# Output projection of the loop with wo as the stationary operand, its result scaled by ScalarE and transposed back, under new step orders

## Chip, cores and metric

One core of a Trainium2 chip. The metric is the device time of one launch in microseconds; the kernel before takes 1048.63 us (median of three runs, 1048.63 to 1048.99).

## The reference

32 items, each with x of 100 x 256 and a context of 361 x 256; 16 heads of 64.

```python
Qh = jnp.einsum('btd,hdk->bhtk', Q, WQ)          # Q = layernorm(x)
Kh = jnp.einsum('btd,hdk->bhtk', K, WK)          # K = V = context
Vh = jnp.einsum('btd,hdv->bhtv', V, WV)
logits = jnp.einsum('bhtk,bhsk->bhts', Qh, Kh) / jnp.sqrt(dk)
attn = jax.nn.softmax(logits + mask * -1000000000.0, axis=-1)
Ah = jnp.einsum('bhts,bhsv->bhtv', attn, Vh)
A = jnp.transpose(Ah, (0, 2, 1, 3)).reshape(Ah.shape[0], Ah.shape[2], -1)
x = x + A @ WO                                   # the projection that is changed
x = x + ffn(layernorm(x))                        # 8-bit fake-quantized, 256 -> 1024 -> 256
```

## The kernel before

Each float32 product is made from three float16 products (high x high, low x high, high x low). After a first stage that makes all queries, a loop handles the items one by one, software-pipelined: a turn does steps of item b and of the next ones. On TensorE a turn has eight key projections (K, 362 columns), six value projections (V, 512 columns), eight pairs of score products (QP, 64-row operands), sixteen products with v (PV, 65 columns), a float32 transpose for the context's scale (CT), and the output projection in two halves (WO) of 12 products each, with attT (128 x 100) loaded as weights and wo (256 columns) moving. K, V and WO take two PSUM banks in turn, and each waits until ScalarE and VectorE have read its bank. VectorE adds each half of WO, times the item's scale out_s, to x. The order of the steps on each engine is fixed by the number that each step has in a table: steps run by number modulo 16, counted from 10, and a low number belongs to a later item. The attention is normalized (NORM), split in two parts (AH on ScalarE, AL on GpSimd) and transposed by two DMAs (AD) into attT. The last item has its own lists of steps, and the feed-forward network follows.

Of the kernel before, what the change touches and what calls it, by code (L numbers as in the profile page):

```python
# [15 lines left out]
F32 = mybir.dt.float32  # L16
# [72 lines left out]
def at(**times):  # L89
# [5 lines left out]
    K=(-4.663, -4.662, -4.044, -3.204, -0.118, 3.617, 5.381, 7.212),  # L95
    V=(-1.994, -1.687, 2.259, 3.715, 7.498, 9.763),
    QP=(-3.626, -3.625, -1.277, -1.276, 3.714, 3.716, 10.034, 10.035),
    PV=(5.422, 7.872, 8.554, 9.892, 10.987, 11.197, 11.407, 11.438, 11.738, 11.892, 13.032, 13.931, 14.722,
        15.545, 17.127, 17.603),
    WO=(21.804, 22.073),  # L100
    CT=(-17.279,))
ACT_STEPS = at(
    K=(-4.216, -3.657, -2.821, -1.327, 3.993, 5.693, 6.045, 7.638),
    V=(0.873, 2.351, 4.587, 5.952, 8.468, 9.799),
    EXP=(-2.297, -0.88, -0.647, 3.478, 4.175, 4.256, 5.767, 6.126, 6.141, 6.889, 8.346, 8.439, 10.716, 11.643,
        12.183, 12.803),
    HA=(-0.825, 3.192, 3.838, 4.57, 6.032, 6.532, 7.599, 9.116, 11.135, 12.025, 13.29),
    AH=(11.13, 16.48, 19.229, 21.667),
    YN=(25.76,),
    MG=(-3.333,),  # L110
    C=(-5.862, -5.853),
    Q=(-5.553, -1.309))
DVE_STEPS = at(
    K=(-5.615, -5.351, -3.23, -0.901, 1.751, 3.113, 4.495, 8.306),
    V=(0.275, 0.496, 2.997, 3.958, 8.768, 9.242),
    WO=(21.857, 22.257),
    MAX=(-3.882, -3.059, -1.231, -0.693, 0.796, 0.988, 2.059, 3.647, 3.801, 4.992, 5.456, 6.523, 9.212, 9.329,
        9.674, 10.424),
    HV=(0.546, 3.738, 6.169, 8.513, 10.482),
    NORM=(9.188, 11.389, 15.791, 17.789),  # L120
    CMAX=(-16.754,),
    CRED=(-15.205,),
    SCALE=(-11.519,),
    LN=(22.935, 23.603, 25.262, 25.558))
SP_STEPS = at(
    DT=(-1.359, 1.676, 2.409, 3.851, 6.037, 7.821, 12.765, 12.997),
    AD=(16.275, 16.719),
    CTX=(-21.874,),
    OUT=(23.248,),
    X=(7.673,))  # L130
POOL_STEPS = at(
    LO=(-1.494, 0.913, 1.642, 2.414, 2.753, 4.811, 6.596, 8.018, 8.18, 8.932, 9.666, 9.739, 11.403, 11.514,
        11.95, 12.74),
    AL=(12.242, 15.918, 18.272, 18.716),
    C=(-5.637, -5.592),
    Q=(-5.115, -0.324),
    RSTD=(25.387,),
    CS=(-8.551,),
    M=(17.325,))
JOBS = {step: t for step, t in PE_STEPS.items() if step[0] in ("K", "V", "WO")}  # L140


def turn(events, part):

    ahead = lambda t: int(t < CUT) + int(t < CUT - H)
    steps = sorted((t + H * ahead(t), kind, n, ahead(t)) for (kind, n), t in events.items())
    assert all(CUT <= t < CUT + H for t, *_ in steps)
    if part == "first" and events in (ACT_STEPS, POOL_STEPS):  # L150
        assert sorted([s[1] for s in steps if s[3]][EARLY]) == ["C", "C", "Q"]
    keep = {"first": (1, 2), "whole": (0, 1, 2), "last": (0,)}[part]
    return [(kind, n, later) for _, kind, n, later in steps if later in keep]


EARLY, LATER = slice(0, 3), slice(3, None)
# [16 lines left out]
def order(events, part, last):  # L173

    return [(kind, n, 0) for kind, n in last] if part == "last" else turn(events, part)
# [7 lines left out]
def build(nc, x, ctxT, mask, wq, wk, wv, wo, w1T, b1, w2T, b2, out):  # L183
# [113 lines left out]
    w2r = place("w2r", [P, NF, D], F32, at=w2r_at)  # L297

# [63 lines left out]
    s_wp, s_x1 = sem("s_wp"), sem("s_x1")  # L362
# [54 lines left out]
    def bank_of(part):  # L417

        order = [(kind, n) for kind, n, _ in turn(JOBS, part)]
        assert part == "last" or len(order) % 2 == 0  # L420
        return {key: proj[g % 2] for g, key in enumerate(order)}
# [77 lines left out]
    def _(sp):  # L499
# [27 lines left out]
        def sp_turn(b, part, steps=slice(None), dummy=False):  # L527
            for kind, n, later in order(SP_STEPS, part, LAST_SP)[steps]:
                a = b + later
                if kind == "DT":  # L530
                    at = 2 * n % RT
                    wait_alone(sp, s_lo, H * a + 2 * n + 2)
                    wait_alone(sp, s_pv, H * a + 2 * n + 2 - RT)
                    sp.dma_start_transpose(pT[:, at:at + 2, :, 0:TR], hl[0:TR, at:at + 2, :, :]).then_inc(s_dt[at // 2], 16)
                elif kind == "AD":
                    wait_alone(sp, s_al, NG * a + 2 * n + 2)
                    wait_alone(sp, s_wp, 2 * a + n - 1)
                    sp.dma_start_transpose(attT[:, 2 * n:2 * n + 2, :, :], ahl[0:TR, 2 * n:2 * n + 2, :, :]).then_inc(s_ad[n], 16)
                elif kind == "OUT":
                    wait_alone(sp, s_x1, 2 * a + 2)  # L540
                    sp.dma_start(out[a], x1_slot(a)).then_inc(s_xo, 16)
                elif kind == "CTX":
                    wait_alone(sp, s_c, KD * a)
                    sp.dma_start(ctx_raw[:, :, :], ctxT[0 if dummy else a].rearrange("(c p) s -> p c s", p=P)).then_inc(s_ctx, 16)
                elif kind == "X":
                    wait_alone(sp, s_x1, 2 * a - 1)
# [3 lines left out]
        sp_turn(-1, "first", slice(0, 1))  # L550
        phase1_over(sp)
        wait_alone(sp, s_zero, PADS + 4)
        sp_turn(-1, "first", slice(1, None))
# [16 lines left out]
    def _(pool):  # L570
# [39 lines left out]
        def pool_turn(b, part, steps=slice(None)):  # L610
            for kind, n, later in order(POOL_STEPS, part, LAST_POOL)[steps]:
# [3 lines left out]
                elif kind == "M":  # L615
                    wait_alone(pool, s_x1, 2 * a)
# [50 lines left out]
        pool_turn(-1, "first", EARLY)  # L667
# [7 lines left out]
        pool_turn(-1, "first", LATER)  # L675
        with pool.Fori(0, B - 1) as b:
            pool_turn(b, "whole")
        pool_turn(B - 1, "last")
# [51 lines left out]
    def _(act):  # L730
# [63 lines left out]
        start(act, (s_kh, s_vh, s_ah, s_exp, s_ha, s_yn, s_ch, s_qh))  # L794

        def act_turn(b, part, steps=slice(None)):
            banks = bank_of(part)
            for kind, n, later in order(ACT_STEPS, part, LAST_ACT)[steps]:
                a, ps = b + later, banks.get((kind, n))
# [19 lines left out]
                elif kind == "AH":  # L819
                    wait(act, s_nrm, NG * a + n + 1)  # L820
                    wait(act, s_wp, 2 * a + n // 2 - 1)
# [33 lines left out]
        act_turn(-1, "first", EARLY)  # L855
# [52 lines left out]
    def _(dve):  # L908
# [408 lines left out]
    def _(pe):  # L1317
        start(pe, (s_kp, s_vp, s_wp, s_qk, s_pv, s_ct))
# [94 lines left out]
        def bank_read(kind, n, a):  # L1413
# [3 lines left out]
            elif kind == "V":  # L1417
                wait(pe, s_v, 2 * ST * a + n + 1)
            else:
                wait(pe, s_x1, 2 * a + n + 1)  # L1420

        def pe_turn(b, part):
            jobs, banks = turn(JOBS, part), bank_of(part)

            before = [(kind, n, later - 1) for kind, n, later in turn(JOBS, "whole")[-2:]]
            for kind, n, later in order(PE_STEPS, part, LAST_PE):
# [44 lines left out]
                elif kind == "QP":  # L1471
# [5 lines left out]
                    wait(pe, s_max, H * a + 2 * n - 2)  # L1477
                    rows = [slice(h * DK, (h + 1) * DK) for h in range(2)]
# [39 lines left out]
                elif kind == "AT":  # L1518
# [135 lines left out]
```

## Time and profile before

| | before |
|---|---|
| time, median of 3 | 1048.63 us |
| span of the profiled execution | 1046.4 us |
| TensorE busy | 1017.4 us (97%) |
| VectorE / ScalarE / GpSimd busy | 918.9 / 868.2 / 786.3 us |
| mean granted clock of TensorE | 0.995 |
| chain that ended last, by engine | PE 92%, DVE 5% |
| 534 to 880 us (346 us): PE / DVE / ACT / POOL busy | 346.00 / 309.90 / 301.12 / 280.24 us |
| the same stretch: granted clock | 1.00 |
| one turn of the loop (a QP step at 503.49 us to the same at 530.57 us) | 27.08 us |
| attT<-ahl, a DMA transpose, issue to landing | 2.9 us |
| ahl<-att: ScalarE / GpSimd | 0.41 / 0.67 us |
| q_all<-front,out_s,q_all on VectorE (the two halves of WO) | 483 ns each |

PE is TensorE, DVE VectorE, ACT ScalarE, POOL GpSimd. The profiled execution spans 1046.4 us beside the timed 1048.63. Matmuls overlap in the pipeline, so the duration of one (273 ns for 256 columns) is longer than its share of the time; what one costs is read from the distance of the starts.

### The profile page before, as it was taken

To read this page: it belongs to the slowest core of one execution; us is meant where nothing else is said; L and a number is where in the kernel's file an instruction comes from. 1 tells how busy PE (TensorE), PEld (TensorE's weight loads), DVE (VectorE), ACT (ScalarE), POOL (GpSimd) and SP (SyncE) were. 2 spreads that over 40 slices of the span, in tenths; PEclk is the share of its full clock that TensorE was granted. 3 is DMA by queue.
4 is the path that set the end of the run, shared out by engine and by line. 5 is a ranking of instruction groups with operands and counts; after the bars stand their busy time and mean duration, and the time that the engine had idled before them with its cause. 6 is when DMAs were issued, how large, how long until landed. Compare 5 with 4: busy or idle time off the path is not lost.

```text
span 1046.4 us, 38342 instructions
## 1 busy us (share of the span) xinstructions
PE 1017.4 (97%) x10877; PEld 653.0 (62%) x10877; DVE 918.9 (88%) x2748; ACT 868.2 (83%) x1828; POOL 786.3 (75%) x1118
## 2 busy tenths in 40 slices
PE   8999999999999999999999999999999999998858
PEld 6664666666666666666666666666666666666327
DVE  7877888888889888888888888888898988886998
ACT  5755888888888888888888888888888888885976
POOL 3356888888888888888888888888888888884880
PEclk9999999999999999999999999999999999999989
DMA  8502676767766677776776766667667666663303
GB/s 246 147 1 55 132 142 137 141 138 143 145 137 138 138 144 145 145 142 137 142 141 137 142 132 142 138 139 141 137 138 143 137 140 139 138 141 77 119 0 127
DMA packets 436830, 137.12 MB, mean 131 GB/s; under 512 B 409058, under 2 KB 435782, under 8 KB 436806
## 3 DMA queue, kind: packets, MB, share of 16 engines
q1 hardware_dynamic: 436806, 136.82, 63.0%
q8 instruction: 13, 0.21, 0.1%
q14 instruction: 11, 0.09, 0.0%
HBM read 28.60 MB, written 6.55 MB: 34 GB/s over the span
## 4 chain that ended last, share of the span: by engine, by line
PE 92%; DVE 5%; issue 1%; ACT 1%; POOL 0%; DVEq 0%; ACTq 0%; POOLq 0%
PE front L384 18%; PE front L386 17%; PE front L385 17%; PE back L1503 14%; PE front L1481 7%; PE tp L1481 6%; PE front L1449 2%; PE front L1450 2%; PE front L1455 2%; DVE hrange L1256 1%; PE front L1620 1%; DVE hrange L1257 1%; PE back L384 1%; PE back L386 1%; PE back L385 1%
## 5 line engine op out<-in xcount | busy, mean ns | idle before, releaser
L635 POOL TENSOR_TENSOR hl<-prob,hl 100x361 f16<-100x361 f32 x511 | 431.4, 853 | 123.7 <-ACT hl L808 75.0
L802 ACT ACTIVATE prob<-prob,nmax 100x361 f32<-100x361 f32 x512 | 291.0, 587 | 8.0 <-DVE nmax L1068 8.0
L1503 PEld LDWEIGHTS back<-v,pT 128*128 128x128 f16 (+1 forms) x4608 | 174.2, 97 | 49.9 <-issue 9.6
L1503 PE MATMUL back<-v,pT 128*128 128x65 f16 (+1 forms) x4608 | 188.3, 193 | 0.0
L808 ACT ACTIVATE hl<-prob 100x361 f16<-100x361 f32 x352 | 176.0, 500 | 4.5
L812 ACT ACTIVATE k_h<-front 128x362 f16<-128x362 f32 x256 | 119.8, 468 | 63.1 <-PE front L386 60.1
L1135 DVE SCALAR_TENSOR_TENSOR k_l<-front,k_h 128x362 f16<-128x362 f32 x256 | 136.4, 533 | 22.6 <-ACT k_h L812 19.5
L1068 DVE CUSTOM_DVE_ANT_0 prob<-tp,mask_g,ngain 100x361 f32<-100x361 f32 x256 | 150.2, 587 | 0.6 <-POOL hl L635 0.6
L1068 DVE CUSTOM_DVE_ANT_0 prob<-front,mask_g,ngain 100x361 f32<-100x361 f32 x256 | 148.4, 589 | 2.5 <-PE front L1481 1.6
L384 PE MATMUL front<-wv_h,ctx_h 128*128 128x512 f16 (+1 forms) x384 | 147.2, 383 | 1.2 <-DVE k_l L1135 1.1
L386 PE MATMUL front<-wv_h,ctx_l 128*128 128x512 f16 (+1 forms) x384 | 145.5, 379 | 0.0
L385 PE MATMUL front<-wv_l,ctx_h 128*128 128x512 f16 (+1 forms) x384 | 145.5, 379 | 0.0
L816 ACT ACTIVATE v<-front 128x512 f16<-128x512 f32 (+1 forms) x192 | 114.2, 595 | 37.0 <-PE front L386 33.1
L1141 DVE SCALAR_TENSOR_TENSOR v<-front,v 128x512 f16<-128x512 f32 (+1 forms) x192 | 129.7, 689 | 15.4 <-ACT v L816 13.5
L384 PE MATMUL front<-ctx_h,wk_h 128*128 128x362 f16 x384 | 122.7, 319 | 1.2 <-DVE k_l L1135 1.1
L386 PE MATMUL front<-ctx_h,wk_l 128*128 128x362 f16 x384 | 121.3, 316 | 0.0
L385 PE MATMUL front<-ctx_l,wk_h 128*128 128x362 f16 x384 | 121.0, 315 | 0.0
L1075 DVE TENSOR_SCALAR_CACHE_REDUCE hl<-prob 100x361 f16<-100x361 f32 x160 | 84.6, 529 | 22.4 <-PE back L1503 22.1
L639 POOL TENSOR_TENSOR ahl<-att,ahl 100x256 f16<-100x256 f32 x127 | 85.3, 672 | 18.4 <-ACT ahl L822 18.3
L384 PE MATMUL front<-wo_h,attT 128*100 128x256 f16 x256 | 70.3, 275 | 1.3 <-ACT attT L832 0.7
L386 PE MATMUL front<-wo_h,attT 128*100 128x256 f16 x256 | 69.8, 273 | 0.0
L385 PE MATMUL front<-wo_l,attT 128*100 128x256 f16 x256 | 69.8, 273 | 0.0
(236 smaller groups left out, 2116.2 us busy)
## 6 DMA issues: line engine op xcount, KB each, us to landing
ctx_raw<-ctxT SPq DMA_DIRECT2D x33, 361.0 KB, 3.1
pT<-hl SPq DMA_TRANSPOSE x254, 3.5
xs<-x SPq DMA_DIRECT2D x8, 400.0 KB
q_all<-x SPq DMA_DIRECT2D x32, 100.0 KB
out<-q_all SPq DMA_DIRECT2D x32, 100.0 KB
xb<-out SPq DMA_DIRECT2D x5, 640.0 KB, 8.3
out<-xb SPq DMA_DIRECT2D x25, 128.0 KB, 1.8
q_all<-wq SPq DMA_DIRECT2D x2, 512.0 KB, 5.5
```

Source lines behind the costliest of these rows:

```text
L384: eng.matmul(dst, lh, rh, start=first, stop=False)
L385: eng.matmul(dst, lh, rl, start=False, stop=False)
L386: return eng.matmul(dst, ll, rh, start=False, stop=final)
L635: pool.tensor_tensor(hl[0:T, n % RT, 1, 0:S], prob[0:T, n % RP, 0:S], hl[0:T, n % RT, 0, 0:S], ALU.subtract).then_inc(s_lo, 1)
L802: act.activation(prob[0:T, n % RP, 0:S], prob[0:T, n % RP, 0:S], ACT.Exp, bias=nmax[0:T, n:n + 1], scale=-1.0).then_inc(s_exp, 1)
L808: act.activation(hl[0:T, h % RT, 0, 0:S], prob[0:T, h % RP, 0:S], ACT.Copy).then_inc(s_ha, 1)
L812: act.activation(k_h[:, n % 4, :], ps[:, 0:SE], ACT.Copy, scale=KS).then_inc(s_kh, 1)
L1068: dve.tensor_tensor_reduce(prob[0:T, n % RP, 0:S], ring[n % RP][0:T, 0:S], mask_g[0:T, 0:S], ngain[0:T, 0:1], 3.0e38, ALU.add, ALU.min, nm ...
L1135: dve.scalar_tensor_tensor(out=k_l[:, n % 4, :], in0=ps[:, 0:SE], scalar=KS, in1=k_h[:, n % 4, :], op0=ALU.mult, op1=ALU.subtract).then_in ...
L1141: dve.scalar_tensor_tensor(out=v[:, 1], in0=ps[0:rows_of(n), :].rearrange("p (h d) -> p h d", h=HT), scalar=VS, in1=v[:, 0], op0=ALU.mult, ...
L1481: ins = pe.matmul(ring[(2 * n + h) % RP][:, 0:SE], qs[rows[h], n, :], ks[rows[h], n % 4, :], start=t == 0, stop=t == 2)
L1503: ins = pe.matmul(obank[j % 2][:, n % GH * DV:(n % GH + 1) * DV], pT[0:r, n % RT, part_ * ST + st, :], v2[half][0:r, st, v, n % HT, :], st ...
```

## The change

In the loop, wo becomes the stationary operand: for each half of the 256 outputs, eight 128 x 128 blocks of wo, in three float16 products each, with 100 columns of attT moving. That makes 48 products of 100 columns for 24 of 256, all in one bank, and the result lies transposed. A new step WC on ScalarE scales it into oT (128 x 200, float32). A new step XT on TensorE transposes it back with two float32 transposes, and VectorE adds it to x once. The last item keeps the old form. WO waits for both DMAs (AD) at its start. All five tables of steps have new numbers, and the turns of B - 2 stand outside the loops of VectorE, ScalarE and GpSimd. The QP pairs (2, 3) have no other step between them now; before, V 3 (3.715) stood between 3.714 and 3.716. In the order of TensorE, steps PV 0 to 2 now stand between WO and XT.

```diff
 PE_STEPS = at(
-    K=(-4.663, -4.662, -4.044, -3.204, -0.118, 3.617, 5.381, 7.212),
-    V=(-1.994, -1.687, 2.259, 3.715, 7.498, 9.763),
-    QP=(-3.626, -3.625, -1.277, -1.276, 3.714, 3.716, 10.034, 10.035),
-    PV=(5.422, 7.872, 8.554, 9.892, 10.987, 11.197, 11.407, 11.438, 11.738, 11.892, 13.032, 13.931, 14.722,
-        15.545, 17.127, 17.603),
-    WO=(21.804, 22.073),
-    CT=(-17.279,))
+    K=(-4.444, -4.443, -2.222, -1.333, 1.778, 4.444, 5.333, 8.444),
+    V=(-0.889, 0.444, 3.556, 4.889, 9.333, 9.778),
+    QP=(-1.778, -1.777, 4, 4.001, 5.778, 5.779, 10.222, 10.223),
+    PV=(6.667, 7.111, 7.556, 8.889, 10.667, 11.111, 12, 12.444, 12.889, 13.333, 15.556, 16, 16.889, 17.333,
+        18.667, 19.111),
+    WO=(22.222,),
+    XT=(24,),
+    CT=(-13.778,))
...
 ACT_STEPS = at(
-    K=(-4.216, -3.657, -2.821, -1.327, 3.993, 5.693, 6.045, 7.638),
-    V=(0.873, 2.351, 4.587, 5.952, 8.468, 9.799),
-    AH=(11.13, 16.48, 19.229, 21.667),
+    K=(-5.231, -4.615, -3.385, -2.462, 0.615, 2.769, 4.308, 7.385),
+    V=(-1.538, 0, 1.538, 3.692, 8.615, 9.231),
+    AH=(15.077, 15.692, 17.231, 17.846),
+    WC=(22.154,))
...
 DVE_STEPS = at(
-    K=(-5.615, -5.351, -3.23, -0.901, 1.751, 3.113, 4.495, 8.306),
-    WO=(21.857, 22.257),
-    MAX=(-3.882, -3.059, -1.231, -0.693, 0.796, 0.988, 2.059, 3.647, 3.801, 4.992, 5.456, 6.523, 9.212, 9.329,
-        9.674, 10.424),
-    NORM=(9.188, 11.389, 15.791, 17.789),
+    K=(-6.17, -5.489, -4.809, -3.447, -0.383, 1.319, 3.021, 5.745),
+    WO=(21.064,),
+    MAX=(-4.128, -3.787, -2.426, -2.085, 0.298, 0.979, 1.66, 2, 3.362, 4.043, 4.723, 5.404, 7.787, 8.468, 9.489, 10.17),
+    NORM=(6.766, 11.532, 14.596, 15.277),
...
 SP_STEPS = at(
-    AD=(16.275, 16.719),
+    AD=(14.308, 16.769),
...
 POOL_STEPS = at(
-    AL=(12.242, 15.918, 18.272, 18.716),
...
-    M=(17.325,))
-JOBS = {step: t for step, t in PE_STEPS.items() if step[0] in ("K", "V", "WO")}
...
+    AL=(13.852, 14.444, 16.222, 17.407),
...
+    M=(13.259,))
+JOBS = {step: t for step, t in PE_STEPS.items() if step[0] in ("K", "V", "WO", "XT")}
...
-    keep = {"first": (1, 2), "whole": (0, 1, 2), "last": (0,)}[part]
-    return [(kind, n, later) for _, kind, n, later in steps if later in keep]
...
+    keep = {"first": (1, 2), "whole": (0, 1, 2), "closing": (0, 1, 2), "last": (0,)}[part]
+    before = [(kind, n, 1) for _, kind, n, later in steps if later == 2 and kind not in DONE and part == "first"]
+    return before + [(kind, n, later) for _, kind, n, later in steps
+                     if later in keep and not (part == "closing" and later == 2 and kind not in DONE)]
...
-                    wait_alone(sp, s_wp, 2 * a + n - 1)
+                    wait_alone(sp, s_wp, a)
...
-                    wait_alone(pool, s_x1, 2 * a)
+                    wait_alone(pool, s_oc, a)
...
-        with pool.Fori(0, B - 1) as b:
+        with pool.Fori(0, B - 2) as b:
             pool_turn(b, "whole")
+        pool_turn(B - 2, "closing")
         pool_turn(B - 1, "last")
...
                     wait(act, s_nrm, NG * a + n + 1)
-                    wait(act, s_wp, 2 * a + n // 2 - 1)
+                    wait(act, s_wp, a)
                     act.activation(ahl[0:T, n, 0, :], att[0:T, n % 2, :], ACT.Copy).then_inc(s_ah, 1)
...
+                elif kind == "WC":
+                    wait(act, s_wp, a + 1)
+                    wait(act, s_iv, a + 1)
+                    wait(act, s_xt1, a)
+                    act.activation(oT[:, :, :], ps[:, 0:KD * T].rearrange("p (k t) -> p k t", k=KD), ACT.Identity,
+                                   scale=out_s[:, 0:1]).then_inc(s_oc, 1)
...
                 elif kind == "WO":
-                    wait(dve, s_wp, 2 * a + n + 1)
                     if n == 0:
                         dve.wait_ge(s_xr, 16 * (a + 1))
                     else:
-                        wait(dve, s_x1, 2 * a + 1)
-                    if n == 0:
-                        wait(dve, s_iv, a + 1)
-                    dve.scalar_tensor_tensor(out=x1_slot(a), in0=ps[0:T, 0:D], scalar=out_s[0:T, 0:1], in1=x1_slot(a),
-                                             op0=ALU.mult, op1=ALU.add).then_inc(s_x1, 1)
+                        wait(dve, s_x1, a + 1)
+                    if part != "last":
+                        wait(dve, s_xt1, a + 1)
+                        dve.tensor_tensor(x1_slot(a), ps[0:T, 0:D], x1_slot(a), ALU.add).then_inc(s_x1, 1)
+                    else:
+                        wait(dve, s_wp, a + n + 1)
+                        if n == 0:
+                            wait(dve, s_iv, a + 1)
+                        dve.scalar_tensor_tensor(out=x1_slot(a), in0=ps[0:T, 0:D], scalar=out_s[0:T, 0:1],
+                                                 in1=x1_slot(a), op0=ALU.mult, op1=ALU.add).then_inc(s_x1, 1)
                 elif kind == "LN":
...
+            elif kind == "WO":
+                wait(pe, s_oc, a + 1)
             else:
-                wait(pe, s_x1, 2 * a + n + 1)
+                wait(pe, s_x1, a + 1)
...
+                    if n == CTJ + 2:
+                        wait(pe, s_cr, a + 2)
...
+                elif kind == "XT":
+                    wait(pe, s_oc, a + 1)
+                    for d in range(KD):
+                        ins = pe.transpose(ps[0:T, d * P:(d + 1) * P], oT[:, d, :], ident[:, :])
+                    ins.then_inc(s_xt1, 1)
                 elif kind == "WO":
                     if part != "last":
-                        pe.wait_ge(s_ad[n], 16 * (a + 1))
-                    else:
-                        pe.wait_ge((s_aca, s_acd)[n], 2)
+                        for m in range(2):
+                            pe.wait_ge(s_ad[m], 16 * (a + 1))
+                        for d in range(KD):
+                            ds = slice(d * P, (d + 1) * P)
+                            for m in range(NM):
+                                ins = split3(pe, ps[:, d * T:(d + 1) * T], (wo_h[:, m, ds], wo_l[:, m, ds]),
+                                             (attT[:, m // 2, m % 2, 0:T], attT[:, m // 2, 2 + m % 2, 0:T]),
+                                             m == 0, m == NM - 1)
+                        ins.then_inc(s_wp, 1)
+                        continue
+                    pe.wait_ge((s_aca, s_acd)[n], 2)
                     for m in range(4 * n, 4 * n + 4):
                         ins = split3(pe, ps[0:T, 0:D], (attT[:, m // 2, m % 2, 0:T], attT[:, m // 2, 2 + m % 2, 0:T]),
                                      (wo_h[:, m, :], wo_l[:, m, :]), m == 4 * n, m == 4 * n + 3)
```

## Rows read from the trace of the kernel before

**Rows 1.** Timeline of TensorE: start us, us, engine, line, operation, out<-in, count.

```profile
507.23 0.29 PE L384 MATMUL front<-wo_h,attT 128*100 128x256 f16 x1
...
509.87 0.32 PE L384 MATMUL front<-ctx_h,wk_h 128*128 128x362 f16 x1
...
517.75 1.27 PE L1503 MATMUL back<-v,pT 128*128 128x65 f16 x36
518.86 0.32 PE L384 MATMUL front<-ctx_h,wk_h 128*128 128x362 f16 x1
...
524.97 0.27 PE L1348 MATMUL front<-ident,cmax 128*128 128x128 f32 x1
525.08 0.43 PE L1503 MATMUL back<-v,pT 128*128 128x65 f16 x9
```

**Rows 2.** Timeline of TensorE, the end of a score pair.

```profile
503.81 0.32 PE L1481 MATMUL front<-k_h,q_l 64*128 64x362 f16 x2
504.06 0.39 PE L384 MATMUL front<-wv_h,ctx_h 128*128 128x512 f16 x1
```

More of the change, by code:

```diff
@@ L94 @@
 PE_STEPS = at(
-    K=(-4.663, -4.662, -4.044, -3.204, -0.118, 3.617, 5.381, 7.212),
-    V=(-1.994, -1.687, 2.259, 3.715, 7.498, 9.763),
-    QP=(-3.626, -3.625, -1.277, -1.276, 3.714, 3.716, 10.034, 10.035),
-    PV=(5.422, 7.872, 8.554, 9.892, 10.987, 11.197, 11.407, 11.438, 11.738, 11.892, 13.032, 13.931, 14.722,
-        15.545, 17.127, 17.603),
-    WO=(21.804, 22.073),
-    CT=(-17.279,))
-ACT_STEPS = at(
-    K=(-4.216, -3.657, -2.821, -1.327, 3.993, 5.693, 6.045, 7.638),
-    V=(0.873, 2.351, 4.587, 5.952, 8.468, 9.799),
-    EXP=(-2.297, -0.88, -0.647, 3.478, 4.175, 4.256, 5.767, 6.126, 6.141, 6.889, 8.346, 8.439, 10.716, 11.643,
-        12.183, 12.803),
-    HA=(-0.825, 3.192, 3.838, 4.57, 6.032, 6.532, 7.599, 9.116, 11.135, 12.025, 13.29),
-    AH=(11.13, 16.48, 19.229, 21.667),
[L109 to L112, printed above, removed]
@@ L113 @@
-DVE_STEPS = at(
-    K=(-5.615, -5.351, -3.23, -0.901, 1.751, 3.113, 4.495, 8.306),
-    V=(0.275, 0.496, 2.997, 3.958, 8.768, 9.242),
-    WO=(21.857, 22.257),
-    MAX=(-3.882, -3.059, -1.231, -0.693, 0.796, 0.988, 2.059, 3.647, 3.801, 4.992, 5.456, 6.523, 9.212, 9.329,
-        9.674, 10.424),
-    HV=(0.546, 3.738, 6.169, 8.513, 10.482),
-    NORM=(9.188, 11.389, 15.791, 17.789),
[L121 to L124, printed above, removed]
-SP_STEPS = at(
-    DT=(-1.359, 1.676, 2.409, 3.851, 6.037, 7.821, 12.765, 12.997),
-    AD=(16.275, 16.719),
-    CTX=(-21.874,),
-    OUT=(23.248,),
-    X=(7.673,))
@@ L131 @@
-POOL_STEPS = at(
-    LO=(-1.494, 0.913, 1.642, 2.414, 2.753, 4.811, 6.596, 8.018, 8.18, 8.932, 9.666, 9.739, 11.403, 11.514,
-        11.95, 12.74),
-    AL=(12.242, 15.918, 18.272, 18.716),
[L135 to L138, printed above, removed]
-    M=(17.325,))
-JOBS = {step: t for step, t in PE_STEPS.items() if step[0] in ("K", "V", "WO")}
+    K=(-4.444, -4.443, -2.222, -1.333, 1.778, 4.444, 5.333, 8.444),
+    V=(-0.889, 0.444, 3.556, 4.889, 9.333, 9.778),
@@ new lines @@
+    QP=(-1.778, -1.777, 4, 4.001, 5.778, 5.779, 10.222, 10.223),
[4 more added lines that the diff above has]
+    CT=(-13.778,))
+ACT_STEPS = at(
+    K=(-5.231, -4.615, -3.385, -2.462, 0.615, 2.769, 4.308, 7.385),
+    V=(-1.538, 0, 1.538, 3.692, 8.615, 9.231),
+    EXP=(-2.154, -1.231, 0.923, 2.154, 3.077, 3.385, 4.615, 5.231, 5.846, 6.462, 7.077, 8, 10.154, 11.077, 12, 12.308),
+    HA=(-0.615, 0.308, 2.462, 4, 4.923, 5.538, 6.769, 7.692, 10.462, 11.692, 12.923),
+    AH=(15.077, 15.692, 17.231, 17.846),
+    YN=(25.846,),
+    MG=(-2.769,),
+    C=(-7.077, -6.462),
+    Q=(-7.692, -1.846),
+    WC=(22.154,))
@@ new lines @@
+DVE_STEPS = at(
+    K=(-6.17, -5.489, -4.809, -3.447, -0.383, 1.319, 3.021, 5.745),
+    V=(-2.766, -1.745, -0.043, 2.34, 7.106, 8.128),
+    WO=(21.064,),
+    MAX=(-4.128, -3.787, -2.426, -2.085, 0.298, 0.979, 1.66, 2, 3.362, 4.043, 4.723, 5.404, 7.787, 8.468, 9.489, 10.17),
+    HV=(-1.064, 2.681, 4.383, 7.447, 10.851),
+    NORM=(6.766, 11.532, 14.596, 15.277),
+    CMAX=(-19.106,),
+    CRED=(-15.362,),
+    SCALE=(-12.298,),
+    LN=(22.085, 22.426, 24.809, 25.149))
+SP_STEPS = at(
+    DT=(-0.462, 2, 3.231, 4.462, 6.923, 9.385, 11.846, 13.077),
+    AD=(14.308, 16.769),
+    CTX=(-21.385,),
+    OUT=(21.692,),
+    X=(8.154,))
@@ L143, in turn @@
+POOL_STEPS = at(
+    LO=(-0.963, -0.37, 2, 2.593, 3.185, 3.778, 4.37, 5.556, 6.148, 6.741, 7.333, 9.704, 10.889, 11.481, 12.074, 12.667),
+    AL=(13.852, 14.444, 16.222, 17.407),
+    C=(-7.481, -6.889),
+    Q=(-5.704, 0.815),
+    RSTD=(23.926,),
+    CS=(-11.037,),
+    M=(13.259,))
+JOBS = {step: t for step, t in PE_STEPS.items() if step[0] in ("K", "V", "WO", "XT")}
 def turn(events, part):
@@ L149, in turn @@
     assert all(CUT <= t < CUT + H for t, *_ in steps)
-    if part == "first" and events in (ACT_STEPS, POOL_STEPS):
-        assert sorted([s[1] for s in steps if s[3]][EARLY]) == ["C", "C", "Q"]
-    keep = {"first": (1, 2), "whole": (0, 1, 2), "last": (0,)}[part]
-    return [(kind, n, later) for _, kind, n, later in steps if later in keep]
-EARLY, LATER = slice(0, 3), slice(3, None)
+    keep = {"first": (1, 2), "whole": (0, 1, 2), "closing": (0, 1, 2), "last": (0,)}[part]
+    before = [(kind, n, 1) for _, kind, n, later in steps if later == 2 and kind not in DONE and part == "first"]
+    return before + [(kind, n, later) for _, kind, n, later in steps
+                     if later in keep and not (part == "closing" and later == 2 and kind not in DONE)]
+DONE = ("CT", "CMAX", "CRED", "SCALE", "CS", "CTX")
+EARLY = {"ACT": [("C", 0, 1), ("C", 1, 1), ("Q", 0, 1)], "POOL": [("C", 0, 1), ("C", 1, 1), ("Q", 0, 1)], "SP": [("CTX", 0, 2)]}
 LAST_PE = [("QP", 6), ("QP", 7)] + [("PV", n) for n in range(4, 10)] + [
@@ L170, with order @@
     ("LO", 12), ("M", 0), ("LO", 13), ("LO", 15), ("AL", 0), ("AL", 1), ("AL", 2), ("POW", 0)]
-def order(events, part, last):
-    return [(kind, n, 0) for kind, n in last] if part == "last" else turn(events, part)
+def order(events, part, last, early=()):
+    if part == "last":
+        return [(kind, n, 0) for kind, n in last]
+    return early if part == "early" else [step for step in turn(events, part) if part != "first" or step not in early]
 S1, INV1, LO1, HI1, S2, INV2, LO2, HI2, SPAN, ZP = range(10)
@@ L297, in build @@
     w2r = place("w2r", [P, NF, D], F32, at=w2r_at)
+    oT_at = w2r_at + NF * D * 4
+    assert oT_at + KD * T * 4 <= top
+    oT = place("oT", [P, KD, T], F32, at=oT_at)
     cursor[0] = w_at
@@ L361, in build @@
     s_ad = [sem(f"s_ad{n}") for n in range(2)]
-    s_wp, s_x1 = sem("s_wp"), sem("s_x1")
+    s_wp, s_oc, s_xt1, s_x1 = sem("s_wp"), sem("s_oc"), sem("s_xt1"), sem("s_x1")
     s_dl, s_dal, s_pt, s_at = sem("s_dl"), sem("s_dal"), sem("s_pt"), sem("s_at")
@@ L417, in bank_of @@
     def bank_of(part):
-        order = [(kind, n) for kind, n, _ in turn(JOBS, part)]
+        order = [(kind, n) for kind, n, _ in turn(JOBS, "first" if part == "early" else part)]
+        if part == "last":
+            assert order == [("WO", 0), ("XT", 0)]
+            order = [("WO", 0), ("WO", 1)]
         assert part == "last" or len(order) % 2 == 0
@@ L525, in _, with sp_turn @@
         sp.dma_start(mask_b[0:T, 0:S], mask).then_inc(s_msk, 16)
-        def sp_turn(b, part, steps=slice(None), dummy=False):
-            for kind, n, later in order(SP_STEPS, part, LAST_SP)[steps]:
+        def sp_turn(b, part, dummy=False):
+            for kind, n, later in order(SP_STEPS, part, LAST_SP, EARLY["SP"]):
                 a = b + later
@@ L536, in sp_turn @@
                     wait_alone(sp, s_al, NG * a + 2 * n + 2)
-                    wait_alone(sp, s_wp, 2 * a + n - 1)
+                    wait_alone(sp, s_wp, a)
                     sp.dma_start_transpose(attT[:, 2 * n:2 * n + 2, :, :], ahl[0:TR, 2 * n:2 * n + 2, :, :]).then_inc(s_ad[n], 16)
                 elif kind == "OUT":
-                    wait_alone(sp, s_x1, 2 * a + 2)
+                    wait_alone(sp, s_x1, a + 1 + int(part == "last"))
                     sp.dma_start(out[a], x1_slot(a)).then_inc(s_xo, 16)
@@ L545, in sp_turn @@
                 elif kind == "X":
-                    wait_alone(sp, s_x1, 2 * a - 1)
+                    wait_alone(sp, s_x1, a)
                     wait_alone(sp, s_q, 2 * (a + 1))
                     sp.dma_start(x1_slot(a), x[a]).then_inc(s_xr, 16)
-        sp_turn(-1, "first", slice(0, 1))
+        sp_turn(-1, "early")
         phase1_over(sp)
         wait_alone(sp, s_zero, PADS + 4)
-        sp_turn(-1, "first", slice(1, None))
+        sp_turn(-1, "first")
         with sp.Fori(0, B - 2) as b:
@@ L608, in next_kept, with pool_turn @@
             pool.tensor_scalar(mid_s[:, :], next_s[:, :], 1.0, None, ALU.mult).then_inc(s_mid, 1)
-        def pool_turn(b, part, steps=slice(None)):
-            for kind, n, later in order(POOL_STEPS, part, LAST_POOL)[steps]:
+        def pool_turn(b, part):
+            for kind, n, later in order(POOL_STEPS, part, LAST_POOL, EARLY["POOL"]):
                 a = b + later
@@ L666, in _ @@
             pool.memset(m, 0.0).then_inc(s_zero, 1)
-        pool_turn(-1, "first", EARLY)
+        pool_turn(-1, "early")
         pool.wait_ge(s_fs, 3)
@@ L674, in _ @@
                 pool.memset(v2[n][:, :, part, :, DK], value).then_inc(s_zero, 1)
-        pool_turn(-1, "first", LATER)
-        with pool.Fori(0, B - 1) as b:
+        pool_turn(-1, "first")
+        with pool.Fori(0, B - 2) as b:
             pool_turn(b, "whole")
+        pool_turn(B - 2, "closing")
         pool_turn(B - 1, "last")
@@ L791, in _, with act_turn @@
             q_chunk(c, c % 2)
-        start(act, (s_kh, s_vh, s_ah, s_exp, s_ha, s_yn, s_ch, s_qh))
-        def act_turn(b, part, steps=slice(None)):
+        start(act, (s_kh, s_vh, s_oc, s_ah, s_exp, s_ha, s_yn, s_ch, s_qh))
+        def act_turn(b, part):
             banks = bank_of(part)
-            for kind, n, later in order(ACT_STEPS, part, LAST_ACT)[steps]:
-                a, ps = b + later, banks.get((kind, n))
+            for kind, n, later in order(ACT_STEPS, part, LAST_ACT, EARLY["ACT"]):
+                a, ps = b + later, banks.get(("WO" if kind == "WC" else kind, n))
                 if kind == "EXP":
@@ L830, in act_turn @@
                     act.wait_ge(s_at, n + 1)
-                    wait(act, s_wp, 2 * a)
+                    wait(act, s_wp, a)
                     act.activation(attT[:, n, :, 0:T], att_bank[n][:, 0:4 * T].rearrange("p (c t) -> p c t", c=4),
                                    ACT.Copy).then_inc(s_aca, 1)
+                elif kind == "WC":
[4 more added lines that the diff above has]
+                                   scale=out_s[:, 0:1]).then_inc(s_oc, 1)
                 elif kind == "YN":
@@ L854, in _ @@
         act.wait_ge(s_id0, 6)
-        act_turn(-1, "first", EARLY)
+        act_turn(-1, "early")
         q_chunk(NB - 1, 1, False)
@@ L859, in _ @@
         act.wait_ge(s_mb, 1)
-        act_turn(-1, "first", LATER)
-        with act.Fori(0, B - 1) as b:
+        act_turn(-1, "first")
+        with act.Fori(0, B - 2) as b:
             act_turn(b, "whole")
+        act_turn(B - 2, "closing")
         act_turn(B - 1, "last")
@@ L1060, in dve_turn @@
             for kind, n, later in order(DVE_STEPS, part, LAST_DVE):
-                a, ps = b + later, banks.get((kind, n))
+                a = b + later
+                ps = banks.get(("XT" if kind == "WO" and part != "last" else "WO" if kind == "WC" else kind, n))
                 if kind == "MAX":
@@ L1091, in dve_turn @@
                     dve.wait_ge(s_at, n + 1)
-                    wait(dve, s_wp, 2 * a)
+                    wait(dve, s_wp, a)
                     dve.tensor_copy(attT[:, n, :, 0:T],
@@ L1095, in dve_turn @@
                 elif kind == "LX":
-                    wait(dve, s_x1, 2 * a + 2)
+                    wait(dve, s_x1, a + 2)
                     dve.tensor_reduce(row[0:T, 10 + n:11 + n], x1_slot(a), AX.X, (ALU.max, ALU.min)[n]).then_inc(s_ln, 1)
@@ L1158, in dve_turn, with ln_step @@
                     else:
-                        wait(dve, s_x1, 2 * a + 1)
-                    if n == 0:
-                        wait(dve, s_iv, a + 1)
-                    dve.scalar_tensor_tensor(out=x1_slot(a), in0=ps[0:T, 0:D], scalar=out_s[0:T, 0:1], in1=x1_slot(a),
-                                             op0=ALU.mult, op1=ALU.add).then_inc(s_x1, 1)
+                        wait(dve, s_x1, a + 1)
[8 more added lines that the diff above has]
+                                                 in1=x1_slot(a), op0=ALU.mult, op1=ALU.add).then_inc(s_x1, 1)
                 elif kind == "LN":
-                    ln_step(n, a)
-        def ln_step(n, a):
+                    ln_step(n, a, part)
+        def ln_step(n, a, part):
             if n == 0:
-                wait_alone(dve, s_x1, 2 * a + 2)
+                wait_alone(dve, s_x1, a + 1 + int(part == "last"))
             elif n == 1:
@@ L1184, in _ @@
         dve_turn(-1, "first")
-        with dve.Fori(0, B - 1) as b:
+        with dve.Fori(0, B - 2) as b:
             dve_turn(b, "whole")
+        dve_turn(B - 2, "closing")
         dve_turn(B - 1, "last")
@@ L1317, in _ @@
     def _(pe):
-        start(pe, (s_kp, s_vp, s_wp, s_qk, s_pv, s_ct))
+        start(pe, (s_kp, s_vp, s_wp, s_xt1, s_qk, s_pv, s_ct))
         pe.wait_ge(s_id, 2)
@@ L1418, in bank_read @@
                 wait(pe, s_v, 2 * ST * a + n + 1)
+            elif kind == "WO":
+                wait(pe, s_oc, a + 1)
             else:
-                wait(pe, s_x1, 2 * a + n + 1)
+                wait(pe, s_x1, a + 1)
         def pe_turn(b, part):
-            jobs, banks = turn(JOBS, part), bank_of(part)
+            jobs, banks = [(kind, n, 0) for kind, n in bank_of(part)] if part == "last" else turn(JOBS, part), bank_of(part)
             before = [(kind, n, later - 1) for kind, n, later in turn(JOBS, "whole")[-2:]]
```

## The prediction

> In the loop TensorE sets the pace: between 534 and 880 us it is busy all 346.00 us at a granted clock of 1.00, while VectorE has 309.90 and ScalarE 301.12. So what shortens TensorE's stream shortens each of the 31 turns of 27.08 us, as long as no new wait opens.
>
> The old WO takes 2.64 us a turn, 509.87 less 507.23, for 24 products of 256 columns [rows 1]. The new one has 48 products of 100 columns. PV shows that short products with a full weight load follow one another closely: 36 of 65 columns take 1.11 us, 31 ns each [rows 1]. At the old WO's rate, 100 columns are 43 ns, so I estimate 2.07 us for 48, 0.57 less. The two transposes of XT come back: the float32 transpose of CT costs 0.11 us [rows 1], so two cost about 0.22. Net 0.35 us less.
>
> The new order gains too. Leaving a score group costs: from its last pair to V passes 0.25 us [rows 2], where 362 columns at full clock need 0.15. I estimate the same 0.1 for entering. One group fewer (V 3 no longer splits QP 2 and 3) saves 0.2 us. Together 0.55 us a turn, 17 us in all, 1032.
>
> Against it stand new waits. WO now needs both DMA transposes at its start, and PV 15 stands about 6.2 us ahead of it, while NORM, AH, AL and the DMA's 2.9 us take over 4.6 without queueing. XT needs ScalarE's WC within the 0.8 us of three PV steps. QP 4 and 5 follow QP 2 and 3 after about 3.1 us, in which VectorE must do four maxima and K 5. VectorE's load falls by about half a microsecond, ScalarE's rises by 0.35. I allow 0.15 to 0.2 us a turn, 5 us in all.
>
> The strongest way to the other side: WO, XT and the score ring each wait some 0.3 us, 0.9 us a turn against 0.55 gained, which ends at 1059 us.
>
> I predict 1037 us, range 1030 to 1050; faster 0.77, same 0.07, slower 0.16.

## The result, and the profile after

The kernel after takes 1034.08 us (median of 4 runs, 1032.72 to 1035.33) beside 1048.81 us before on the same chip: ratio 0.9864, 95% interval 0.985 to 0.9877, 14.7 us less.

| | before | after |
|---|---|---|
| span of the profiled execution | 1046.4 us | 1032.9 us |
| PE / DVE / ACT / POOL busy | 1017.4 / 918.9 / 868.2 / 786.3 | 1004.1 / 916.9 / 876.8 / 786.2 |
| chain that ended last | PE 92%, DVE 5% | PE 89%, DVE 5%, issue 2% |
| start to the K 0, 1 step of the first turn | 84.71 us | 84.44 us |
| 31 turns, K 0, 1 to K 0, 1 | 837.41 us | 825.86 us |
| the first of them; mean of the other 30 | 24.98; 27.08 us | 25.53; 26.68 us |
| shortest of the 30 | 27.07 us | 26.59 us |
| last K 0, 1 to the end of the span | 124.28 us | 122.6 us |

The turns are read from the starts of the merged K 0, 1 step in the timeline of TensorE, one in each turn. Of the 13.5 us by which the span is shorter, 11.55 lie in the 31 turns, 0.27 ahead of them and 1.7 behind them. The last lies in the last item: there the old form is kept, but its first WO half starts 34.80 us behind the last K 0, 1 for 36.70 before. Up to the first transpose of hl (the softmax in two float16 parts, transposed on TensorE in the last item) it is 29.67 for 30.50 us (the wait for GpSimd's hl there is 0.47 us for 1.78); 0.49 of these 0.83 us stand already at QP 6, from the shorter stream. From that transpose to the WO half it is 5.13 for 6.20 us, and there the granted clock differs. Each line has a stretch in us and its length, the busy us of PE, PEld (weight loads), DVE, ACT and POOL, the granted clock, the share of the DMA engines and GB/s. Before:

```profile
952.62:958.82 6.20, 5.51 (x98) 5.28 (x99) 3.10 (x10) 3.12 (x8) 3.76 (x6) 0.72 0.02 4
```

After:

```profile
939.97:945.10 5.13, 4.09 (x98) 3.80 (x99) 3.42 (x11) 3.42 (x9) 3.50 (x6) 1.00 0.10 16
```

In the trace of before the granted clock is 0.50 (1.2 GHz) from 952.84 to 956.25 us, right behind the wait of 1.78 us. The six traces of this case whose clock stays at 1.00 there, the kernel after's among them, have 5.12 or 5.13 us for this stretch, the three with such a drop 6.20 to 6.68. So 1.07 us of the shorter end go with the clock, and not with fewer steps.

The timeline of TensorE of the kernel after answers [rows 1] and [rows 2] (start us, us, engine, line, operation, out<-in, count):

```profile
501.62 0.32 PE L1507 MATMUL tp<-k_h,q_l 64*128 64x362 f16 x2
501.86 0.22 PE L389 MATMUL front<-attT,wo_h 128*128 128x100 f16 x1
...
503.99 0.99 PE L1529 MATMUL back<-v,pT 128*128 128x65 f16 x27
504.82 0.40 PE L1557 MATMUL front<-ident,oT 128*100 128x128 f32 x2
505.06 0.32 PE L389 MATMUL front<-ctx_h,wk_h 128*128 128x362 f16 x1
...
512.38 1.27 PE L1529 MATMUL back<-v,pT 128*128 128x65 f16 x36
513.48 0.32 PE L389 MATMUL front<-ctx_h,wk_h 128*128 128x362 f16 x1
```

WO takes 503.99 less 501.86, 2.13 us, where the two halves took 2.64 [rows 1]: 48 products, 44 ns each. XT takes 505.06 less 504.82, 0.24 us. From the last score product to WO pass 0.24 us, as much as to V before [rows 2]: WO does not wait for its two transfers in this turn. PV is unchanged, 1.10 us for 36.

ScalarE in the kernel after shows how the scaling comes in between (timeline of ScalarE; in brackets its idle time before, and what ended it):

```profile
503.44 0.58 ACT L811 ACTIVATE prob<-prob,nmax 100x361 f32<-100x361 f32 x1
504.20 0.43 ACT L847 ACTIVATE oT<-front,out_s 128x200 f32<-128x200 f32 x1 [0.17 <-PE front L391]
504.52 0.59 ACT L811 ACTIVATE prob<-prob,nmax 100x361 f32<-100x361 f32 x1
```

ScalarE was free and waited for WO's end. WC starts 0.21 us behind the start of the PV steps and takes 0.43 us; the PV steps end at 504.82, and XT follows at once.

The stretch 534 to 880 us of the kernel after, in the same columns as above:

```profile
534.00:880.00 346.00, 346.00 (x4250) 219.95 (x4249) 313.85 (x975) 308.80 (x689) 284.54 (x404) 1.00 0.71 142
```

TensorE is still never idle by this view, and the clock is the full one. A turn is not free of waits, though. Distances of starts in TensorE's timeline, over 30 turns of each kernel, show what the busy share hides:

| step, start to start of the next | before | after |
|---|---|---|
| WO | 2.64 us | 2.13 us |
| XT | - | 0.24 us |
| entries into a score group, above the plain step | 5 x 0.1 us | 4 x 0.1 us |
| leaving one, above the plain step | 5 x 0.1 us | 4 x 0.1 us |
| V 1, ahead of PV 12 (shortest 1.29) | - | mean 1.35, longest 1.59 us |
| CT, ahead of PV 14 (shortest 0.10) | - | mean 0.13, longest 0.32 us |
| all 28 steps of before: longest less shortest | 0.01 to 0.02 us | - |

Before, no step of the loop varied; after, the starts of PV 12 and PV 14 do. The wait of WO for its second attT transfer opened once, in the second turn: 0.44 us pass from the last score product to WO (127.89 to 128.33 us) for the plain 0.24. One start ahead of PV 12, in the timeline of TensorE of the kernel after, shows 0.27 us from the last V product to PV, where plain V products are 0.22 apart.

```profile
519.17 0.38 PE L390 MATMUL front<-wv_l,ctx_h 128*128 128x512 f16 x1
519.38 0.38 PE L391 MATMUL front<-wv_h,ctx_l 128*128 128x512 f16 x1
519.65 0.72 PE L1529 MATMUL back<-v,pT 128*128 128x65 f16 x18
```

### The profile page after: what moved, and what is told of

It reads as the page before. It is cut to its first block, busy times and chain, and to the rows that moved or that the text cites. A ratio compares the mean times of both kernels' runs of the same rounds, so it can differ in the third digit from the quotient of the medians.

```text
span 1032.9 us, 39766 instructions
## 1 busy us (share of the span) xinstructions
PE 1004.1 (97%) x11683; PEld 637.1 (62%) x11683; DVE 916.9 (89%) x2717; ACT 876.8 (85%) x1859; POOL 786.2 (76%) x1118
## 4 chain that ended last, share of the span: by engine, by line
PE 89%; DVE 5%; issue 2%; ACT 1%; POOL 1%; DMA 1%; SPq 0%; DVEq 0%; ACTq 0%; POOLq 0%
PE front L389 17%; PE front L390 16%; PE front L391 16%; PE back L1529 13%; PE front L1507 7%; PE tp L1507 6%; PE front L1473 2%; PE front L1474 2%; PE front L1479 2%; DVE hrange L1278 1%; PE front L1659 1%; DVE hrange L1279 1%; PE back L389 1%; PE back L390 1%; PE back L391 1%
## 5 line engine op out<-in xcount | busy, mean ns | idle before, releaser
L643 POOL TENSOR_TENSOR hl<-prob,hl 100x361 f16<-100x361 f32 x511 | 426.5, 855 | 66.7 <-ACT hl L817 55.3
L811 ACT ACTIVATE prob<-prob,nmax 100x361 f32<-100x361 f32 x512 | 294.4, 588 | 4.9 <-DVE nmax L1085 0.6
L1529 PEld LDWEIGHTS back<-v,pT 128*128 128x128 f16 (+1 forms) x4608 | 163.7, 97 | 39.1 <-issue 18.7
L1529 PE MATMUL back<-v,pT 128*128 128x65 f16 (+1 forms) x4608 | 178.0, 193 | 1.4 <-DMA pT<-hl 1.2
L1158 DVE SCALAR_TENSOR_TENSOR v<-front,v 128x512 f16<-128x512 f32 (+1 forms) x192 | 132.6, 691 | 6.2 <-ACT v L825 5.0
L389 PE MATMUL front<-attT,wo_h 128*128 128x100 f16 x496 | 68.4, 208 | 0.1
L390 PE MATMUL front<-attT,wo_h 128*128 128x100 f16 x496 | 68.0, 208 | 0.0
L391 PE MATMUL front<-attT,wo_l 128*128 128x100 f16 x496 | 68.0, 208 | 0.0
```

Source lines behind the costliest of these rows:

```text
L389: eng.matmul(dst, lh, rh, start=first, stop=False)
L390: eng.matmul(dst, lh, rl, start=False, stop=False)
L391: return eng.matmul(dst, ll, rh, start=False, stop=final)
L643: pool.tensor_tensor(hl[0:T, n % RT, 1, 0:S], prob[0:T, n % RP, 0:S], hl[0:T, n % RT, 0, 0:S], ALU.subtract).then_inc(s_lo, 1)
L811: act.activation(prob[0:T, n % RP, 0:S], prob[0:T, n % RP, 0:S], ACT.Exp, bias=nmax[0:T, n:n + 1], scale=-1.0).then_inc(s_exp, 1)
L1158: dve.scalar_tensor_tensor(out=v[:, 1], in0=ps[0:rows_of(n), :].rearrange("p (h d) -> p h d", h=HT), scalar=VS, in1=v[:, 0], op0=ALU.mult, ...
```

## Experiments

Theory 1 is that TensorE's stream sets the time, so that the new form, the groups of score products and the waits simply add. Its rivals are that the orders bring all of the gain, or the form all of it in any order.

### The orders alone, first try

The new orders with the old output projection. The second half of WO takes the place of XT, so that the banks alternate as after.

```diff
-    WO=(22.222,),
-    XT=(24,),
+    WO=(22.222, 24),
...
-    WC=(22.154,))
...
-    WO=(21.064,),
+    WO=(21.064, 21.4),
```

> The new orders on all engines, with the old output projection in two halves (attT as weights, wo moving, VectorE scales and adds twice; the second half stands where the float32 transposes stood). Theory 1 (TensorE's stream sets the time, form and orders add): the form is worth 0.27 us a turn, so a turn takes 26.68 + 0.27 = about 26.95 us against 27.08 before, and the kernel about 1042.5 us, 0.6% under before. Theory 2 (the orders bring the whole gain, the form gives back in transposes and weight loads what it takes off): a turn of 26.7 us, 1034 us. Theory 3 (the orders bring nothing by themselves): 27.08 us, 1049 us.

It took 1055.26 us, ratio 1.0074 (1.0056 to 1.0092), 27.36 us a turn. No theory had this. The timeline of TensorE shows the last product of WO and K 7, that of VectorE its two additions (x2, the second of which waits for WO's second half):

```profile
515.91 0.27 PE L385 MATMUL front<-wo_l,attT 128*100 128x256 f16 x1
516.02 0.27 PE L386 MATMUL front<-wo_h,attT 128*100 128x256 f16 x1
516.39 0.33 PE L384 MATMUL front<-ctx_h,wk_h 128*128 128x362 f16 x1
```

```profile
515.34 0.59 DVE L1070 CUSTOM_DVE_ANT_0 prob<-tp,mask_g,ngain 100x361 f32<-100x361 f32 x1
515.85 0.08 DVE L1070 DVE_READ_ACCUMULATOR2_ANT nmax<- 100x1 f32 x1
515.85 1.08 DVE L1164 SCALAR_TENSOR_TENSOR q_all<-front,out_s,q_all 100x256 f32 x2
```

K 7 starts 0.37 us behind the last product, where 0.11 is the plain distance. It needs the bank of the first half, which VectorE reads only from 515.85 to about 516.33, though that half ended near 513.91. The wait is made by the place of VectorE's addition, which this run chose, and so the run doesn't measure the orders.

### Form alone

The new output projection in the old orders. Only PV 0 fits between WO and XT, since K 7 and V 4 need the banks.

```diff
-    WO=(21.804, 22.073),
+    WO=(21.4,),
+    XT=(22,),
...
+    WC=(22.6,))
...
-    WO=(21.857, 22.257),
+    WO=(22.6,),
```

> The new output projection (wo as weights, WC on ScalarE, XT, one add) in the old orders of all engines; only PV 0 stands between WO and XT, because a bank and the next key projection leave no other place. Theory 1: the stream alone would be 27.08 - 0.51 + 0.24 = 26.81 us a turn, but WC needs about 0.65 us from the end of WO to the start of XT and PV 0 covers 0.27 of it, so a wait of about 0.4 us opens, and WO may wait up to 0.4 us for the second attT transfer: 27.2 to 27.6 us a turn, 1052 to 1064 us. Theory 2 (form neutral, all gain from orders): 27.1 us a turn, 1049 us. Rival (the form pays by itself in any order): 26.8 us, 1040 us.

It took 1082.3 us, ratio 1.033 (1.0311 to 1.035), 28.20 us a turn: beyond the range of theory 1, and far from both rivals. Its timeline of TensorE names the waits:

```profile
523.84 0.32 PE L394 MATMUL front<-ctx_h,wk_l 128*128 128x362 f16 x1
524.78 0.20 PE L392 MATMUL front<-attT,wo_h 128*128 128x100 f16 x1 [0.63 <-DMA attT<-ahl]
...
526.86 0.21 PE L394 MATMUL front<-attT,wo_l 128*128 128x100 f16 x1
526.90 0.44 PE L1532 MATMUL back<-v,pT 128*128 128x65 f16 x9
527.58 0.42 PE L1560 MATMUL front<-ident,oT 128*100 128x128 f32 x2 [0.25 <-ACT oT L850]
527.85 0.32 PE L392 MATMUL front<-ctx_h,wk_h 128*128 128x362 f16 x1
```

Over 30 turns the step ahead of WO is 0.81 us longer than before, PV 0 (with the wait of XT) 0.41, and K 7 0.15. WO takes 0.52 less and XT 0.26 more: 27.08 + 0.81 + 0.41 + 0.15 - 0.52 + 0.26 = 28.19. The arithmetic of the products is as forecast; the wait for the second attT transfer was twice what was expected. Part of it comes from the place of WO in this run: it stands ahead of PV 0, which before stood ahead of WO, so it is due 0.27 us earlier. The form doesn't pay by itself in these orders.

### Five score groups again

The kernel after with PV 4 between QP 6 and QP 7.

```diff
-    PV=(6.667, 7.111, 7.556, 8.889, 10.667, 11.111, ...
+    PV=(6.667, 7.111, 7.556, 8.889, 10.2225, 11.111, ...
```

> The kernel after with one number changed: PV 4 stands between the score pairs QP 6 and QP 7, so that there are five groups of score products in a turn again. Theory 1 (each group costs about 0.1 us on entry and 0.1 us on leaving): 0.2 us more a turn, 26.88 us at the mean, 6 us in all, about 1040 us. Rival (the gaps at a score group are waits for the operands and not the switch): no more than 0.02 us a turn, 1034 to 1035 us.

It took 1042.13 us, ratio 0.9947 (0.9929 to 0.9966) to before. The shortest turn is 26.80 us for 26.59 after, 0.21 more. The second turn took 30.78 us, 2.0 of it a wait of WO for the attT transfer; without it the mean is 26.86, 0.19 more. The timeline shows the price: 0.25 us from the last product of QP 6 to PV, and 0.38 for nine products of PV, which otherwise take 0.27.

```profile
515.16 0.32 PE L1507 MATMUL front<-k_h,q_l 64*128 64x362 f16 x2
515.41 0.45 PE L1529 MATMUL back<-v,pT 128*128 128x65 f16 x9
515.79 0.33 PE L1507 MATMUL tp<-k_h,q_h 64*128 64x362 f16 x2
```

So the steady part is theory 1's. The rest of the 8 us is mostly the one long turn at the start: in the trace, the 2.0 us of waiting are followed by 3.41 us (from 130.9 us) at a granted clock of 0.50 (1.2 GHz), and there WO takes 3.25 us for 2.13 and the three PV steps 1.28 for 0.83.

### XT right behind WO

The kernel after with XT at 22.3 for 24, so that PV 0 to 2 stand behind it.

> The kernel after with one number changed: XT stands right behind WO and the three PV steps behind XT. Theory 1 (WO's end, the scaling on ScalarE and the start of XT take about 0.65 us, which the three PV steps cover): XT waits 0.65 to 0.7 us in each turn, so the turn takes about 27.35 us and the kernel about 1055 us, above before. Rival (ScalarE's queue is so tight that the place of XT matters little, or the other engines' slack gives the wait back): under 0.2 us more a turn, under 1040 us.

It took 1057.55 us, ratio 1.0096 (1.0076 to 1.0117), 27.41 us a turn, 0.73 more than after. The timeline of TensorE:

```profile
514.54 0.21 PE L391 MATMUL front<-attT,wo_l 128*128 128x100 f16 x1
515.27 0.42 PE L1557 MATMUL front<-ident,oT 128*100 128x128 f32 x2 [0.52 <-ACT oT L847]
515.56 0.99 PE L1529 MATMUL back<-v,pT 128*128 128x65 f16 x27
```

0.73 us pass from the last product to XT, 0.04 of it the product's own. The way over ScalarE costs 0.68 us, and the three PV steps, 0.83 us, are what hides it. The turn as a whole is 0.73 us longer, so nothing is given back elsewhere.

### The orders alone, second and third try

VectorE's additions at 20.2 and 21.41, for 21.064 and 21.4; the kernel after beside it.

> The new orders with the old output projection again, but VectorE's two additions moved: the first goes ahead of the maximum of head 10 and the residual of head 8 (number 20.2 for 21.064), the second behind the maximum of head 11 (21.41). In the first try the key projection K 7 began 0.28 us late in each turn, behind VectorE's first addition, which stood too late in its order. Theory 1 (stream, form and orders add): that wait goes, a turn takes about 26.95 to 27.0 us, 0.1 under before, and the kernel 1043 to 1046 us; the form is then worth about 0.3 us a turn in the same orders. Rival (the new orders suit only the new form, and the old form meets another wait in them): a turn stays at 27.2 us or over, and the kernel at 1050 us or over.

> The kernel after, unchanged, on the same chip as the run beside it, so that the two forms are compared in the same orders: 26.68 us a turn at the mean and 0.986 of the time before. If the new form is worth 0.3 us a turn, it is 9 to 10 us ahead of the old form in the new orders.

The second try took 1060.62 us, ratio 1.0108 (1.0091 to 1.0125), 27.47 us a turn; the kernel after 1033.94 us, ratio 0.9858 (0.9842 to 0.9874). The wait ahead of K 7 is gone (0.92 us from K 7 to PV 3, WO 1.33), and another stands ahead of V 4: PV 3 takes 0.67 us for 0.27, as V 4 needs the bank that the second addition, now late, has to read. In the third try the second addition stands at 21.064.

> The new orders with the old output projection, VectorE's first addition at 20.2 and its second at 21.064, ahead of the maximum of head 11. The wait of K 7 (0.28 us, first try) went with the first addition at 20.2, and the wait of V 4 (0.40 us, second try) came with the second at 21.41. Theory 1 (stream, form and orders add): neither wait is left, a turn takes 27.0 to 27.1 us with the transfer waits that stay, about 1046 to 1049 us, level with before or 0.3% under; the form is then worth 0.35 to 0.4 us a turn in these orders. Rival (the old form cannot run in these orders without a new wait): 27.3 us a turn or more, 1054 us or more.

It took 1046.15 us (10 runs), ratio 0.9978 (0.9969 to 0.9988), 27.05 us a turn over the 30 turns: theory 1. VectorE's additions now fall where the halves end, with work in between (timeline of VectorE of the third try):

```profile
510.13 0.48 DVE L1164 SCALAR_TENSOR_TENSOR q_all<-front,out_s,q_all 100x256 f32 x1
510.53 0.52 DVE L1077 TENSOR_SCALAR_CACHE_REDUCE hl<-prob 100x361 f16<-100x361 f32 x1
510.97 0.08 DVE L1077 DVE_READ_ACCUMULATOR hl<-prob 100x1 f32 x1
510.97 0.59 DVE L1070 CUSTOM_DVE_ANT_0 prob<-tp,mask_g,ngain 100x361 f32<-100x361 f32 x1
511.49 0.08 DVE L1070 DVE_READ_ACCUMULATOR2_ANT nmax<- 100x1 f32 x1
511.59 0.48 DVE L1164 SCALAR_TENSOR_TENSOR q_all<-front,out_s,q_all 100x256 f32 x1
```

And TensorE has the old form with no wait behind it (its timeline, another turn):

```profile
480.82 0.31 PE L384 MATMUL front<-wo_h,attT 128*100 128x256 f16 x1
...
482.17 1.07 PE L1508 MATMUL back<-v,pT 128*128 128x65 f16 x27
483.08 0.29 PE L384 MATMUL front<-wo_h,attT 128*100 128x256 f16 x1
...
484.40 0.32 PE L384 MATMUL front<-ctx_h,wk_h 128*128 128x362 f16 x1
```

From WO to K 7 this is 484.40 less 480.82, 3.58 us, for 505.06 less 501.86, 3.20 us after: the form is worth 0.38 us here. That is more than the 0.27 us by which WO and XT together are shorter than the two halves side by side (2.64 less 2.13 and 0.24), as the halves stand apart in this run: WO in its two parts has 1.35 and 1.32 us, 0.03 more than in one, and the PV steps between them take 0.91 for 0.83. The old projection with its halves side by side in the new orders was not run, so how much of the 0.38 us it would win back is not shown.

## Why the prediction was right, and where it was off

The main cause: TensorE's stream in the loop became shorter, by 0.40 us in each turn (27.08 to 26.68 us at the mean of 30 turns), and TensorE never waited long enough to give it back. By the distances of starts two things shorten the stream. The new output projection with its two transposes takes 2.37 us (2.13 and 0.24) where the two old halves took 2.64, 0.27 us less. And a turn has four groups of score products for five, 0.2 us less. New waits of 0.09 us a turn stand against that.

The two are not independent. With the new orders but the old projection, its halves apart and VectorE's two additions well placed, the kernel took 1046.15 us, 0.9978 of before (0.9969 to 0.9988), and 27.05 us a turn; with the new projection in the same orders 0.9858 (0.9842 to 0.9874), and 26.68. In these orders the form is thus worth 1.2% or about 12.6 us, and the orders without it 2.3 us. The new form in the old orders took 1082.3 us. So the gain needs both.

**TensorE sets the pace, so its stream is what counts: right.** Between 534 and 880 us it is busy all 346.00 us in both kernels, at a granted clock of 1.00, and the steps' distances add up to the turn. XT moved next to WO made TensorE wait 0.68 us and the turn 0.73 us longer: no slack gave it back.

**48 products of 100 columns take 2.07 us: 2.13.** They run 44 ns apart, with a full weight load for each. The Trainium skill's page "TensorE: Matmul & The Clock Gate", in the section on the back-to-back issue gap, gives for an isolated product at the full clock a gap of the columns over 2.4 plus 2.5 ns; for 100 columns this is 44.2 ns, an estimate by that page, and the trace agrees. The same section gives about 81 ns a product of 128 columns for a stream of loads and products. By that rate 48 products would take 3.9 us, an estimate by that page; the trace has 2.13 us, and the measurement decides.

**Two float32 transposes for 0.22 us: 0.24.** Together with WO that is 0.27 us less a turn, for 0.35 forecast: the new products were 0.06 us and the transposes 0.02 us dearer than estimated.

**One score group fewer saves 0.2 us: right in size.** Setting one PV step between two score pairs of the kernel after made the shortest turn 0.21 us longer. The Trainium skill's page "TensorEngine Tiling (Array Packing)", under Key Properties, says that a change of the tiling mode drains TensorE; with 64-row score products between 128-row ones, the trace agrees, at 0.1 us a change. Yet the old projection in the new orders came out only 0.03 us a turn under before. There its halves stand apart, with three PV steps between them: the three together take 3.60 us for 3.47 (2.64 and 0.83), 0.13 us more, and waits ahead of the later PV steps take another 0.05.

**Waits of 0.15 to 0.2 us a turn for the output projection's transfers, for the scaled copy and for the score ring: the step that missed.** None of the three opened in the steady loop. The projection follows the scores after the plain 0.24 us, and only in the second turn 0.2 us later; it stands 6.7 us behind the last PV step of its item, for 6.2 forecast. The transposes follow the PV steps at once. What opened were waits ahead of two PV steps (12 and 14), 0.09 us a turn at the mean over the shortest turn of 26.59. These steps wait for the transposes of their head pairs, and where TensorE stood idle ahead of PV the profile names such a transfer (1.2 us in all); for the short gaps that it counts as busy, this is read from the program.

**The sum, 17 us from the stream less 5 us for waits, 12 in all: near by luck.** The 31 turns together are 11.55 us shorter. The stream's gain was put too high (0.55 us a turn; 27.08 less the shortest turn of 26.59 is 0.49) and so were the waits (0.15 to 0.2 us; 0.09), and the two misses cancel; the first turn is 0.55 us longer, as it also is with the old projection in the new orders. The forecast of 1037 us still came out 3 us too high, as it had the part outside the turns at nothing: there the trace is 2.0 us shorter, 1.7 of it in the last item. Of that, 1.07 us lie in a stretch in which the trace of before has 3.41 us at a granted clock of 0.50 (1.2 GHz), and the trace of after stays at 1.00. The 0.27 us ahead of the loop are within what executions differ by: this part takes 84.44 and 84.54 us in two traces of the kernel after, and 85.17 with the old projection in the new orders. What is left is the difference between the traced executions, 13.5 us, and the medians, 14.7.

**The other side, waits of 0.9 us a turn: a real danger.** The new form in the old orders took 1082.3 us, ratio 1.033 (1.0311 to 1.035): the wait for the second attT transfer added 0.81 us a turn, that of XT for the scaled copy 0.41, and K 7 another 0.15. Part of the first stems from the place of the projection there, 0.27 us earlier in the stream than before. The form and the orders are one change: the old orders start WO about 6 us behind PV 15, and the old form needs the second transfer only with its second half; and they leave only one PV step to stand between WO and XT.

The orders' own 2.3 us are hardly in the turns: with the old projection in the new orders the 31 turns take 836.9 us for 837.4. They are mostly in the last item, where the stretch from the last K 0, 1 step to the end takes 122.6 us, as with the new projection, for 124.3 before. Here too 1.1 us of it stand where the trace of before has its stretch at 1.2 GHz. Of the nine traces of this case three have such a stretch there: before, the new form in the old orders, and the old projection in the new orders with VectorE's second addition too late. In these three TensorE had waited 1.27 to 1.78 us for GpSimd's hl ahead of it, in the six others 0.34 to 1.10 us. So the orders may have kept the clock up by a shorter wait, but that is not shown, and no run took apart which of the moved steps shortens it.

## What to carry to other kernels

Where TensorE is never idle, count its stream by the distances of starts, and swap the operands if that lowers the columns that move: 48 products of 100 columns beat 24 of 256, even with twice the weight loads and two transposes back. Before such a swap, list what must now be ready at its start and what must stand between it and its return: in the old orders the waits for these came to 1.37 us a turn, and the new form took 1082.3 us there for 1033.94 in the new ones. Compare the granted clock of the stretches before a shorter one is put down to the change. A change tried by halves needs its own order: one misplaced addition on VectorE hid what the orders bring, twice, by 0.3 to 0.4 us a turn.

## What the runs showed of the hardware

- A change between 64-row and 128-row products cost 0.1 us each way, in all five or four groups of every turn.
- 128 x 128 float16 weight loads are hidden behind products of 100 columns (44 ns apart), and nearly so behind 65 columns (31 ns), though one load is shown with 0.10 us.
- TensorE at 100% busy was hiding waits: 346.00 of 346 us busy, and yet 0.09 us a turn of waiting. The modelled ends of the matmuls (0.2 to 0.4 us) cover short gaps; only the distances of starts show them.
- From the end of a product through a 0.43 us copy on ScalarE and back to TensorE took 0.68 us, so 0.25 us for the two hand-overs.
- After TensorE had waited 2.0 us for a transfer, the granted clock was 0.50 for 3.41 us, and 48 products of 100 columns took 3.25 us for 2.13 (the run with a PV step between two score pairs, second turn). In the last item of the kernel before, 3.41 us at the same clock stretched the work from the first transpose of hl to WO from 5.13 to 6.20 us.
